# A graph layer that sums gathered rows by one-hot products: one extra product per straddling group instead of four, and no zero products

**Profiler page.** How to read it: one execution, slowest core, us unless ns; L and a number is a source line. 1 busy time by engine, 2 the same in 40 slices (tenths; PEclk the granted TensorE clock), 3 DMA queues, 4 the chain that set the end, 5 groups by cost and what they waited for, 6 DMA issues and landing times.

```text
span 3373.2 us, 84334 instructions
## 1 busy us (share of the span) xinstructions
PE 3131.2 (93%) x9820; PEld 1682.3 (50%) x9821; DVE 1780.5 (53%) x5065; ACT 1659.4 (49%) x2513; POOL 2341.4 (69%) x2469
## 2 busy tenths in 40 slices
PE   8399999999999969999999999968999999999999
PEld 8244444454444435454545455534555555555554
DVE  8654444444445435555556555545555555555554
ACT  0045555555555435555555555545555555555554
POOL 0277777777777667777777777747777777777762
PEclk9999999999999989999999999989999999999999
DMA  4777777877877768888888888857777777777773
GB/s 163 274 231 239 239 239 239 239 240 239 239 239 239 215 206 243 253 254 253 253 253 253 254 253 253 254 182 228 233 238 240 234 227 222 232 229 231 229 216 109
DMA packets 284720, 784.92 MB, mean 233 GB/s; under 512 B 62377, under 2 KB 62546, under 8 KB 283752
## 3 DMA queue, kind: packets, MB, share of 16 engines
q0 software_dynamic: 196560, 644.25, 64.1%
q10 hardware_dynamic: 55824, 102.78, 8.9%
q1 hardware_dynamic: 31368, 29.86, 2.9%
HBM read 725.30 MB, written 51.38 MB: 230 GB/s over the span
## 4 chain that ended last, share of the span: by engine, by line
PE 44%; POOL 32%; issue 15%; DMA 3%; SPq 1%; DVE 1%; ACTq 1%; ACT 1%; POOLq 1%; DVEq 0%; PEldq 0%
POOL rows L391 31%; PE agg_ps L954 18%; PE prod_ps L897 7%; PE agg_ps L950 5%; PE prod_ps L901 5%; PE agg_ps L951 5%; DMA rows<-table,src_body 2%; PE turn_ps L866 2%; SPq L338 1%; PE turn_ps L913 1%; PE agg_ps L921 1%; PE turn_ps L911 1%; DMA table<-rows 1%; ACT part_hi L540 1%; PE agg_ps L931 0%
## 5 line engine op out<-in xcount | busy, mean ns | idle before, releaser
L391 POOL DMA_INDIRECT rows<-table,src_body x2418 | 2297.5, 950 | 961.0 <-issue 898.9
L537 ACT ACTIVATE hi_ps<-rows 128x512 fp32r<-128x512 f32 x1248 | 707.7, 593 | 1233.4 <-DMA rows<-table,src_body 815.6
L798 DVE TENSOR_TENSOR part_lo<-rows,hi_ps 128x512 fp32r<-128x512 f32 x1248 | 800.6, 682 | 618.7 <-ACT hi_ps L537 617.8
L954 PE MATMUL agg_ps<-rows,whole_hot 128*128 128x512 f32 x2340 | 1120.6, 599 | 0.0
L950 PE MATMUL agg_ps<-part_hi,onehot 128*128 128x512 f32 x1248 | 650.5, 521 | 165.1 <-ACT part_hi L540 133.6
L540 ACT ACTIVATE part_hi<-rows 128x1024 fp32r<-128x1024 f32 x624 | 649.6, 1041 | 0.0
L792 DVE TENSOR_SCALAR onehot<-window,dst_rel 128x128 fp32r<-128x128 bf16 x1248 | 318.1, 305 | 595.4 <-issue 496.2
L954 PEld LDWEIGHTS agg_ps<-rows,whole_hot 128*128 128x128 f32 x2340 | 447.3, 191 | 323.8 <-issue 268.5
L951 PE MATMUL agg_ps<-part_lo,onehot 128*128 128x512 f32 x1248 | 495.2, 397 | 0.0
L950 PEld LDWEIGHTS agg_ps<-part_hi,onehot 128*128 128x128 f32 x1248 | 237.0, 190 | 406.1 <-issue 378.7
L792 DVE TENSOR_SCALAR whole_hot<-window,dst_rel 128x128 f32<-128x128 bf16 x1248 | 314.8, 305 | 0.0
(11 more groups left out here) (117 smaller groups left out, 2002.7 us busy)
## 6 DMA issues: line engine op xcount, KB each, us to landing
tail<-table SPq DMA_DIRECT2D x4992, 2.0 KB
rows<-table,src_body POOLq DMA_INDIRECT x2418
mine<-table ACTq DMA_DIRECT2D x147, 256.0 KB, 4.6
table<-z ACTq DMA_DIRECT2D x98, 256.0 KB
pair<-x_rows ACTq DMA_DIRECT2D x49, 256.0 KB
y_rows<-z ACTq DMA_DIRECT2D x49, 256.0 KB
rows<-x_rows SPq DMA_DIRECT2D x3, 2048.0 KB, 19.5
table<-rows ACTq DMA_DIRECT2D x3, 2048.0 KB, 16.8
```

The costliest lines, as they stand in the source:

```text
L391: pool.indirect_dma_start(place, None, table[layer], bass.IndirectOffsetOnAxis(ap=src_body[:, b, s, c:c + 1], axis=0))\
L537: act.activation(hi_ps[:, (s * PAIRED + c) % HI_BANKS, :], rows[:, s, c * D:(c + 1) * D], ACT.Copy).then_inc(hi_ps_made, 1)
L798: dve.tensor_tensor(part_lo[:, s % SPLIT, c * D:(c + 1) * D], rows[:, s, c * D:(c + 1) * D], hi_ps[:, (s * PAIRED + c) % HI_BANKS, :], ALU ...
L954: last = pe.matmul(to, hot, from_rows, start=False, stop=False)
```

**Old kernel.**

| | us |
|---|---|
| median of three runs | 3377.03 |
| the profiled execution | 3375.01 |
| its span | 3373.2 |
| TensorE busy (93% of the span) | 3131.2 |
| GpSimd busy (69%) | 2341.4 |
| VectorE, ScalarE busy | 1780.5, 1659.4 |
| first and last gather of the first layer start | 142.3, 1168.96 |
| of the second | 1193.68, 2219.37 |
| of the third | 2252.30, 3314.1 |

**Task.**

```python
def _gcn_layer(x, W, b, src, dst, n_nodes):
    h = x @ W
    deg = segment_sum(ones, dst, n_nodes) + 2.0
    dinv = where(deg > 0, rsqrt(deg), 0.0)
    msgs = h[src] * (dinv[src] * dinv[dst])[:, None]
    agg = segment_sum(msgs, dst, n_nodes)
    return agg + h * (2.0 * dinv * dinv)[:, None] + b
...
y = relu(_gcn_layer(relu(_gcn_layer(x, W1, b1)), W2, b2))
x = _layernorm(x + y)
x_l = x @ W_l.T + b_l
agg = segment_sum(x_l[src], dst, n_nodes)
x = _layernorm(x + agg / maximum(deg, 1.0)[:, None] + x @ W_r.T)
```

**Change tried.** A chunk that lies wholly in one tile is multiplied once, into that tile's bank (`bank_of`); only the chunk in which the tile border falls is multiplied twice. Its second product is an fp32 product with the whole rows and the one one-hot `straddle_hot`, it comes first in the group, and it opens the next bank (`start=True`), so that the product with zeros at each border is gone. The number of the straddling chunk is worked out at the start and read by TensorE and VectorE with a register load. In every group the two whole chunks come first, and TensorE waits for the split parts only behind them. In the third layer the closing zero product is 128 columns wide instead of 512, and the tile's own rows are loaded by DMA to where TensorE transposes them, without ScalarE's copy. ScalarE takes the sums at the end of its step instead of near its beginning. The two single-row buffers become the last two rows of the ring.

```diff
-        rows = sb("rows", [P, SLOTS, CHUNKS * D], fp32)
+        rows = sb("rows", [P, BODY + 1, D], fp32)
...
-        onehot_next = sb("onehot_next", [P, NEXTS, PAIRED, P], fp32r)
         whole_hot = sb("whole_hot", [P, SPLIT, CHUNKS - PAIRED, P], fp32)
-        whole_hot_next = sb("whole_hot_next", [P, NEXTS, CHUNKS - PAIRED, P], fp32)
+        straddle_hot = sb("straddle_hot", [P, NEXTS, P], fp32)
...
-                            sp.dma_start(tail[q:q + 1, 1, :], table[layer][bass.ds(row, 1), :])\
+                            sp.dma_start(rows[q:q + 1, BODY, :], table[layer][bass.ds(row, 1), :])\
...
+            act.wait_ge(edges_loaded, 16)
+            act.activation(dst_rel[:, :], dst_c, ACT.Copy).then_inc(targets_made, 1)
...
-                    if layer == 2:
-                        act.wait_ge(mine_loaded[layer], t * 16 + 16)
-                        act.activation(pair[:, 0, :], mine[:, bass.ds(t % MINE, 1), :], ACT.Copy).then_inc(own_taken, 1)
...
+                def load_own(k):
+
+                    act.dma_start(pair[:, 0, :], table[layer][bass.ds(k * P, P), :]).then_inc(mine_loaded[layer], 16)
...
                 def step(t):
-                    with act.If(t > 0):
-                        take_turned(back(act, t, 1))
-                    act.nop()
-                    take_sums(t)
                     if normed:
                         with act.If(t > 2):
                             take_root(back(act, t, 3))
                         act.nop()
-                    with act.If(t < LAST - 1):
-                        load_mine(ahead(act, t, 2))
+                    with act.If(t > 0):
+                        take_turned(back(act, t, 1))
+                        if layer == 2:
+                            load_own(t)
                     act.nop()
+                    if layer < 2:
+                        with act.If(t < LAST - 1):
+                            load_mine(ahead(act, t, 2))
+                        act.nop()
...
+                    take_sums(t)
...
+            link(dve.tensor_tensor(ends_over, chunk_tile[:, 1], lowest, ALU.is_gt))
+            link(dve.tensor_tensor(begins_over, chunk_tile[:, 0], lowest, ALU.is_gt))
+            link(dve.tensor_tensor(mixed[:, :, 0:CHUNKS - 1], ends_over[:, :, 0:CHUNKS - 1], begins_over[:, :, 1:CHUNKS],
+                                   ALU.subtract))
+            link(dve.tensor_reduce(group_notes[:, 2, :], ends_over, AX.X, ALU.add))
+            dve.tensor_reduce(group_notes[:, 3, :], mixed[:, :, 0:CHUNKS - 1], AX.X, ALU.max).then_inc(raw_made, 1)
...
+            straddler = masked_f[:, 3 * GROUPS:4 * GROUPS]
+            link(dve.tensor_scalar(straddler, over_f, keep, -1.0, ALU.mult, ALU.mult))
+            link(dve.tensor_scalar(straddler, straddler, float(CHUNKS), None, ALU.add))
...
+            for c in range(1, CHUNKS):
+                link(dve.tensor_scalar(later, lo_all[:, GROUPS:2 * GROUPS], float(c), float(P), ALU.is_lt, ALU.mult))
+                link(dve.tensor_tensor(rel[:, :, c], rel[:, :, c], later, ALU.subtract))
...
                             with dve.If(dve.snap(meets_two, min_val=0, max_val=1) > 0):
 
                                 dve.wait_ge(split_free, dve.snap(next_used[s % NEXTS]))
-                                for c in range(CHUNKS):
-                                    made = dve.tensor_scalar(hot_of(onehot_next, whole_hot_next, s % NEXTS, c), window[:, P:2 * P],
-                                                             dst_rel[:, bass.ds(i * BODY + (s * CHUNKS + c), 1)], None,
-                                                             ALU.is_equal)
-                                made.then_inc(onehot_next_made, 1)
+                                k = dve.value_load(ranges[0:1, bass.ds(3 * GROUPS + i * SLOTS + s, 1)], min_val=0,
+                                                   max_val=CHUNKS - 1)
+                                dve.tensor_scalar(straddle_hot[:, s % NEXTS, :], window[:, P:2 * P],
+                                                  dst_rel[:, bass.ds(i * BODY + (s * CHUNKS) + k, 1)], None,
+                                                  ALU.is_equal).then_inc(straddle_hot_made, 1)
...
-                        last = pe.matmul(to, zeros[:, :], wide_zeros, start=False, stop=True)
+                        last = pe.matmul(agg_ps[:, bass.ds(t % SUMS, 1), 0:P], zeros[:, :],
+                                         zeros[:, :].rearrange("p (o n) -> p o n", o=1), start=False, stop=True)
...
-                def add_chunks(t, s, paired, whole, h, chunks):
...
+                def add_chunk(bank, s, c):
+                    to = agg_ps[:, bass.ds(bank, 1), :]
                     q = s % SPLIT
-                    for c in chunks:
-                        hot = hot_of(paired, whole, h, c)
-                        if c < PAIRED:
-                            pe.matmul(to, hot, part_hi[:, q, c * D:(c + 1) * D], start=False, stop=False)
-                            last = pe.matmul(to, hot, part_lo[:, q, c * D:(c + 1) * D], start=False, stop=False)
-                        else:
-                            from_rows = final if c == CHUNKS - 1 else rows[:, s, c * D:(c + 1) * D]
-                            last = pe.matmul(to, hot, from_rows, start=False, stop=False)
-                    return last
+                    if c < PAIRED:
+                        hot = onehot[:, q, c, :]
+                        pe.matmul(to, hot, part_hi[:, q, c * D:(c + 1) * D], start=False, stop=False)
+                        return pe.matmul(to, hot, part_lo[:, q, c * D:(c + 1) * D], start=False, stop=False)
+                    at = s * CHUNKS + c
+                    chunk = rows[:, at, :] if at < BODY - 1 else rows[:, bass.ds(odd + at, 1), :]
+                    return pe.matmul(to, whole_hot[:, q, c - PAIRED, :], chunk, start=False, stop=False)
+
+                def bank_of(t, k, c):
+
+                    pe.reg_alu(past[c], k, c, ALU.subtract)
+                    pe.reg_alu(past[c], past[c], 31, ALU.logical_shift_right)
+                    return pe.snap((t + pe.snap(past[c], min_val=0, max_val=1)) % SUMS)
+
+                def place_of(s, k):
+
+                    if s < SLOTS - 1:
+                        return s * CHUNKS + k
+                    pe.reg_alu(half, pe.snap(odd + k), 2, ALU.logical_shift_right)
+                    return s * CHUNKS + k + pe.snap(half, min_val=0, max_val=1)
...
+                            pe.wait_ge(gathered[s], whole_m if s < SLOTS - 1 else final_m)
+
+                            def split_made():
+                                pe.wait_ge(hi_made, n + (s + 1))
+                                pe.wait_ge(lo_made, pieces_done + ((s + 1) * PAIRED + HI_BANKS))
+
                             with pe.If(hi > lo):
-                                add_chunks(lo, s, onehot, whole_hot, s % SPLIT, range(CHUNKS - 1, CHUNKS))
-                                finish(lo)
+                                pe.wait_ge(agg_taken[layer], lo + 1)
+                                k = pe.value_load(ranges[0:1, bass.ds(3 * GROUPS + i * SLOTS + s, 1)], min_val=0,
+                                                  max_val=CHUNKS - 1)
                                 v = pe.snap(pe.snap(met_two) + 1)
                                 pe.reg_mov(met_two, v)
-                                pe.wait_ge(onehot_next_made, v)
-                                last = add_chunks(hi, s, onehot_next, whole_hot_next, s % NEXTS, range(CHUNKS))
+                                pe.wait_ge(straddle_hot_made, v)
+                                stand_alone(pe)
+                                pe.matmul(agg_ps[:, bass.ds(hi % SUMS, 1), :], straddle_hot[:, s % NEXTS, :],
+                                          rows[:, bass.ds(place_of(s, k), 1), :], start=True, stop=False)
+                                for c in range(PAIRED, CHUNKS):
+                                    add_chunk(bank_of(lo, k, c), s, c)
+                                split_made()
+                                for c in range(PAIRED - 1, 0, -1):
+                                    add_chunk(bank_of(lo, k, c), s, c)
+                                add_chunk(pe.snap(lo % SUMS), s, 0).then_inc(split_free, 1)
+                                close(lo)
+                            with pe.Else():
+                                bank = pe.snap(lo % SUMS)
+                                for c in range(PAIRED, CHUNKS):
+                                    add_chunk(bank, s, c)
+                                split_made()
+                                for c in range(PAIRED):
+                                    last = add_chunk(bank, s, c)
                                 last.then_inc(split_free, 1)
```

More of the change, by code:

```diff
@@ L46, in gnn_program @@
     LAST = TILES - 1
-    NUMBERS = 3 * GROUPS + 1
-    FIRST = SPLIT * PAIRED * D * 2 + (SPLIT + NEXTS) * CHUNKS * P
+    NUMBERS = 4 * GROUPS + 1
```

(82 more changed lines are left out.)

20 lines of the change are left out of this document (8 added, 12 removed).

**Forecast.** The prediction took gather issue to bound two layers and TensorE the third. From 3377 us it took 4, 38, 19 and 6 and added 3, giving 3313; it expected 3314 us, range 3298 to 3334.

**Outcome.** Slower: a run takes 1.3% more time than it did.

The kernel became slower: 3421.84 us (median, 3420.32 to 3422.92) against 3377.01 us, a ratio of 1.0131 with a 95% interval of 1.0116 to 1.0146. The profiled execution took 3422.22 us. The forecast was 3314 us.

The account below looks back on a forecast made before the run.

Parts of the forecast that it names:

- First step: First two layers: GpSimd's issue of gathers is the limit, untouched by the change; 4 us saved in both together.
- Second step: TensorE's products: second set (257.7 + 140.3 + 113.4 us) and zero products go, 144 fp32 products add some 137; about 430 go.
- Third step: Third layer, where TensorE was taken to set the pace: 1061.8 us fall to the pace of gather issue, 38 us less.
- the gathers' floor: Least time for a layer's 819 gathers at GpSimd's issue pace: 818 x 1.252 = 1024 us.
- Fourth step: After the third layer's last gather: TensorE is a ring of groups behind; 59 us become about 40, 19 less.
- The gaps between layers: The two gaps of 25 and 33 us at layer borders lose 3 us each, 6 in all.
- VectorE's work at the start: Start of the kernel: VectorE's added work costs 3 us.
- The named way to a slower kernel: TensorE, waiting in each group, has its clock fall; at 0.8 throughout, kernel about 3460 us; slower given 0.04.

**Why the prediction was wrong.**

**The main cause.** In the third layer it is TensorE's instruction stream, its register loads, bank computations and branches, that limits the kernel after. At each tile border the change made the stream's own work grow from 3.98 to 6.15 us per group, while the products there fell from 5.7 to 3.6 us. With that register work gone from the border group and all products kept (the chunks then go to one bank and the border product takes a fixed row) the kernel took 3317.69 us instead of 3421.84; with the bank computations alone gone, 3360.36 us. Three unused register loads per border, added to the kernel before, took it from 3375.38 to 3416.60 us. The dose sets the time in both kernels: with 3.95, 4.86 and 6.15 us of stream in a border group the third layer's gathers took 1025.3, 1049.2 and 1107.1 us with the products of the kernel after, and with 3.98, 4.73 and 6.04 us they took 1061.8, 1069.1 and 1100.6 us with those of the kernel before.

**The sum over a border.** By the spacing of records, the second set of four chunks and the product with zeros that opened the next bank took 2.86 us; the border product takes 0.86 us, and the narrower closing product 0.15 us less than the old one. So 2.15 us of products go per border, 103 us over the layer's 48. Against that stand pauses of TensorE between products, beyond that spacing: 143 of the 1000 us from 2350 to 3350 us, where it was 7 of 964 us before. Scaled to the layer, an estimate, they grew from 7 to 158 us. The difference of 151 and 103 us, 48 us, is near what the layer lost: its gathers went from 1061.8 to 1107.1 us. (The profile's own idle time is 108 of those 1000 us, since it shows a record as longer than its spacing.)

**Why the kernel before did not show it.** There, too, a plain group's instructions (3.23 us) were longer than its products (2.64 us). Three things covered that: the 7.7 us of weight products and transposes of each tile, the border group, whose products (5.7 us) were longer than its instructions (3.98 us), and the queue between stream and array. Behind the weight products of each tile that queue was full and the stream stood still. This standing still shrank from 5.5 to 4.1 us a tile, but the stream's work grew by 2.4 us a tile. The zero products and the double products were part of the cover, and the change removed them. The Trainium skill, on the page "Advanced Engine Details and Errata", section "Sequencer Loop", says that an engine instruction is pushed into a queue for engine instructions and that a control instruction starts executing in microcode; the trace agrees, with control instructions running during earlier products and 33 records at most ahead of them.

**First step: the gathers set the pace of two layers.** Right. They take 1024.5 and 1024.8 us, 3 us less in both together; 4 us were forecast.

**Second step: about 430 us of TensorE's work go.** Mis-sized. The busy times that were added up, 257.7, 140.3 and 113.4 us for the second set, overlap: products of 0.39 us start 0.23 us apart. By spacing, the second set took 381 us and not 511, and the border products take 124 us. With the products with zeros a border saves 2.0 us in the first two layers and 2.15 us in the third, 295 us over 144 borders; the busy time fell by 199 us. The Trainium skill says on the page "Perfetto Trace Analysis", in the note at its head, that for judging how close a kernel is to roofline matmul busy time is a bad metric, because matmuls are pipelined; this trace agrees that they are, by those 0.39 and 0.23 us. This error alone would not have turned the sign: the run without the register work, with just these products, took 3317.69 us.

**Third step: the third layer falls to the gathers' floor, 38 us less.** This is the step that failed. "Busy for 199.3 of 200 us" was read as the array setting the pace, so that fewer products mean a faster layer. That held for the kernel before, but it left out how close behind the instruction stream was. The register load and the bank computations of the new branch stood in the diff and had no term in the sum. The layer took 45.3 us more. In the run without that register work it took 1025.3 us, 36.5 us less than before: the floor was right, the way to it was not.

**Fourth step: 59 us after the last gather become 40.** Measured 61.5 us, since TensorE was again behind; without the register work 38.7 us. The gaps between layers, forecast 3 us shorter each, measured 0.1 us shorter and 1.8 us longer, and VectorE's work at the start cost 1 us, not 3.

**The named way to a slower kernel did not happen.** It was a falling clock. The granted clock in the third layer is 0.99, and in the first, where TensorE is busy for 869 instead of 932 of 1000 us, 0.98. The run without the register work was granted 0.966 to 0.970 over its span, less than the 0.974 to 0.978 of the kernel after, and was 104 us faster. The kernel came out slower, to which 4 chances in 100 had been given, and by another mechanism.

**What did not matter.** With the order of whole and split chunks turned back the kernel took 3425.84 us, and with ScalarE's sums moved back to their old place 3428.53 us.

**What to carry to other kernels.**

Before taking work off a busy TensorE, add up the register, branch and semaphore instructions that its stream runs per loop turn and set them beside the products, counted by the spacing of their records; where they are close, products are also the cover of the control work, and a branch that trades a product for a register load and a few computed addresses can lose. A gap in front of a group's first product whose releaser is "issue" is the sign to look for. Size what is removed by the spacing of records, not by the busy time of pipelined ones.

**What the runs showed of the hardware.**

A register load on TensorE took 0.30 us by itself (median of 432), and one such load lengthened the stream by 0.75 us (from 3.98 to 4.73 us) with the steps that go with it. A computed bank took 0.26 us in its main instruction and about 0.45 us in all. TensorE's stream ran ahead of the array until 16 or 17 matmul records and 16 weight loads were outstanding, and stopped there. Records of fp32 products of 512 columns start 0.43 us apart and fp32r products 0.23 us apart. A start-to-start distance misleads where the two kinds meet: the first fp32r product is recorded 0.03 us behind the last fp32 record and the next one 0.64 us behind it (2866.11, 2866.14 and 2866.78 us in the kernel after). From the last fp32 record to that next one it is 0.66 us, the sum of 0.43 and 0.23 us, so changing from one kind to the other cost nothing that this trace shows.
